# Sums of exponentials through GpSimd, and a normalised context made in layer 1, in a fused eight-part kernel

### What does this kernel compute?

```python
def _L3_xattn_ref(x, latents, ln1_w, ln1_b, ln2_w, ln2_b, Wq, Wkv, Wo):
    xn = _layernorm(x, ln1_w, ln1_b)
    latn = _layernorm(latents, ln2_w, ln2_b)
    q = latn @ Wq
    kv_input = jnp.concatenate([xn, latn], axis=1)
    kv = kv_input @ Wkv
    k, v = jnp.split(kv, 2, axis=-1)
    q, k, v = (heads(q), heads(k), heads(v))
    scale = 1.0 / np.sqrt(np.sqrt(DIM_HEAD))
    weight = jnp.einsum('bhld,bhnd->bhln', q * scale, k * scale)
    weight = jax.nn.softmax(weight.astype(jnp.float32), axis=-1).astype(weight.dtype)
    out = jnp.einsum('bhln,bhnd->bhld', weight, v)
    out = out.transpose(0, 2, 1, 3).reshape(b, l, INNER)
    return out @ Wo
...
x = x + _L3_xattn_ref(ctx_1024, _layernorm(x, axis=-1), L3_xattn_ln1_w, ...)
```

### What does the change do?

GpSimd adds the twelve chunks' exponentials into four chunks, adds the latents' into the first of them, and one round of four matmuls with ones sums these four. The buffer for them, `EA`, lies over the weight matrices of the earlier layers, which are now one tile. The normalisation and weighting of the context leave VectorE in the last layer: GpSimd makes them during layer 1, in four passes per batch; SyncE loads each context, saves the normalised one to a buffer in HBM, and the last layer loads that. The reciprocal standard deviations are made before layer 1.

```diff
+        EA = mats[0:CK, 0:4 * UNIT].rearrange("p (c n) -> p c n", c=4)
...
+            def keep(b):
+                stand(sp, S("weighted1"), b + 1)
+                sp.dma_start(normal[bass.ds(b, 1), :, :, :].rearrange("a p c d -> p (a c) d"),
+                             NAT[:, :, :]).then_inc(S("normal_saved"), 16)
+                stand(sp, S("normal_saved"), 16 * (b + 1))
...
+            context(0, NAT[:, :, :], "nat_in1")
             with sp.Fori(0, NB // 2 - 1) as i:
                 for par in (0, 1):
                     b = 2 * i + par + 2
                     stand(sp, S("ct_used1"), b - 1)
                     transposed(b, CTS[1][par], f"ct_in1{par}")
+                    keep(b - 2)
+                    context(b - 1, NAT[:, :, :], "nat_in1")
...
-                context(b, NAT[:, :, :], "nat_in3")
+                sp.dma_start(NAT[:, :, :], normal[bass.ds(b, 1), :, :, :].rearrange("a p c d -> p (a c) d"))\
+                  .then_inc(S("nat_in3"), 16)
...
+                def normalise(b):
+                    stand(pool, S("nat_in1"), 16 * (b + 1))
+                    for k, (by, op) in enumerate((
+                            (cmv[:, bass.ds(b * CH, CH), 0:1].to_broadcast([CK, CH, D]), ALU.subtract),
+                            (crs[:, bass.ds(b * CH, CH)].rearrange("p (c a) -> p c a", a=1)
+                             .to_broadcast([CK, CH, D]), ALU.mult),
+                            (w1B[0:CK, :].rearrange("p (a d) -> p a d", a=1).to_broadcast([CK, CH, D]), ALU.mult))):
+                        pool.tensor_tensor(NAT[:, :, :], NAT[:, :, :], by, op).then_inc(S("normal1"), 1)
+                        stand(pool, S("normal1"), 3 * b + k + 1)
+                    pool.tensor_tensor(NAT[:, :, :], NAT[:, :, :],
+                                       b1B[0:CK, :].rearrange("p (a d) -> p a d", a=1).to_broadcast([CK, CH, D]),
+                                       ALU.add).then_inc(S("weighted1"), 1)
...
                 with pool.Fori(1, NB // 2) as i:
                     for par in range(2):
+                        if layer == 1:
+                            normalise(2 * i + par - 2)
                         stand(pool, S(f"s_ready{layer}"), TILES_B * (2 * i + par - 1))
                         build(2 * i + par, par)
...
+            def add_exponentials(u, up):
+                if not (isinstance(u, int) and u == 0):
+                    stand(pool, S("summed3"), u)
+                stand(pool, S("exp_made3"), 3 * u + 2)
+                pool.tensor_tensor(EA, SU[0:CK, up, 0:4, :], SU[0:CK, up, 4:8, :], ALU.add).then_inc(S("part_added3"), 1)
+                stand(pool, S("exp_made3"), 3 * u + 3)
+                stand(pool, S("part_added3"), 2 * u + 1)
+                pool.tensor_tensor(EA, EA, SU[0:CK, up, 8:12, :], ALU.add).then_inc(S("part_added3"), 1)
+                stand(pool, S("part_added3"), 2 * u + 2)
+                pool.tensor_tensor(EA[0:NQ, 0, :], EA[0:NQ, 0, :], SU[0:NQ, up, CH, :], ALU.add).then_inc(S("added3"), 1)
...
-                    keys_queries(2 * i + par, par)
+                    b = 2 * i + par
+                    keys_queries(b, par)
+                    add_exponentials(2 * b - 2, 0)
+                    values(b, par)
+                    add_exponentials(2 * b - 1, 1)
...
                     for c in cs:
-                        pe.matmul(o[:, 0:UNIT], V3[0:size(c), par, c, :], SU[0:size(c), up, c, :],
-                                  start=(c == 0), stop=(c == chunks - 1))
-                    for c in cs:
-                        at = QUAD * (c % 4)
-                        mm = pe.matmul(PS[at:at + 1, 3, 0:UNIT], ones[0:size(c), 0:1], SU[0:size(c), up, c, :],
-                                       start=(c < 4), stop=(c == CH or 9 <= c < CH))
+                        mm = pe.matmul(o[:, 0:UNIT], V3[0:size(c), par, c, :], SU[0:size(c), up, c, :],
+                                       start=(c == 0), stop=(c == chunks - 1))
+                    if p == 0:
+                        sums(u, up)
...
+                def sums(u, up):
+                    stand(pe, S("sums_out3"), u + PRIME)
+                    stand(pe, S("added3"), u + 1)
+                    for m in range(4):
+                        mm = pe.matmul(PS[QUAD * m:QUAD * m + 1, 3, 0:UNIT], ones[0:CK, 0:1], EA[:, m, :],
+                                       start=True, stop=True)
+                    mm.then_inc(S("summed3"), 1)
...
-                        act.wait_ge(S("weighed3"), u + WEIGHED)
+                        act.wait_ge(S("summed3"), u)
...
+                    if not first and not last:
+                        act.wait_ge(S("added3"), u)
                     copies(range(4))
...
-                    if prep and s % 2 == 0:
-                        weight(cnt, b + 1)
-                    if s % 2 == 1 and not (isinstance(b, int) and b >= NB - 2):
-                        normalise(cnt, b + 2)
...
-                normalise(cnt, 0)
-                weight(cnt, 0)
-                normalise(cnt, 1)
```

More of the change, by code:

```diff
@@ L139, in mark @@
         return self.base + self.k
-MARKS = 34
+MARKS = 32
 class Ring:
@@ L167, in blocks_per, with megakernel @@
     return (FF1, FF2)[which] // 128
-def megakernel(nc, A, scratch, out):
+def megakernel(nc, A, scratch, normal, out):
     ctx = ExitStack()
@@ L196, in megakernel @@
         rstd = sb("rstd", [NQ, NB])
[L199 to L202, removed]
+        mats = sb("mats", [D, (12 + 11) * D])
+        wq = [mats[:, 2 * i * D:(2 * i + 2) * D].rearrange("p (a d) -> p a d", a=2) for i in range(2)]
+        wk = [mats[:, (4 + 2 * i) * D:(6 + 2 * i) * D].rearrange("p (a d) -> p a d", a=2) for i in range(2)]
+        wv = [mats[:, (8 + i) * D:(9 + i) * D] for i in range(2)]
+        wo = [mats[:, (10 + i) * D:(11 + i) * D] for i in range(2)]
         COLS = ["bq0", "bq1", "bq2", "bk0", "bk1", "bk2", "bv", "bf", "bi", "bc", "in_c", "w1", "b1", "w2", "b2"]
@@ L208, in megakernel @@
         grow = sb("grow", [1, 2, NEXP])
-        TW = sb("TW", [D, 11, D])
+        TW = mats[:, 12 * D:23 * D].rearrange("p (n d) -> p n d", d=D)
         SUB = sb("SUB", [128, 3, T])
@@ L431, in _ @@
                     transposed(b, CTS[1][par], f"ct_in1{par}")
+                    keep(b - 2)
+                    context(b - 1, NAT[:, :, :], "nat_in1")
+            keep(NB - 2)
+            context(NB - 1, NAT[:, :, :], "nat_in1")
+            keep(NB - 1)
             sp.wait_ge(S("ct_used1"), NB)
@@ L519, in queries @@
                 build(1, 1)
+                if layer == 1:
+                    pool.wait_ge(S("w_l3s"), 16 * 4)
+                    pool.wait_ge(S("crs_made"), 1)
                 with pool.Fori(1, NB // 2) as i:
                     for par in range(2):
+                        if layer == 1:
+                            normalise(2 * i + par - 2)
                         stand(pool, S(f"s_ready{layer}"), TILES_B * (2 * i + par - 1))
                         build(2 * i + par, par)
+                if layer == 1:
+                    normalise(NB - 2)
+                    normalise(NB - 1)
             load(colat["bv"], column(A["L0_xattn_bv"]), "w_l0")
@@ L627, in _ @@
             pool.wait_ge(S("moe_done"), 2)
-            pool.wait_ge(S("w_l3s"), 16 * 4)
             pool.wait_ge(S("xn_ready"), 8)
@@ L644, in keys_queries, with values @@
                                  Q3[:, :, bass.ds(b * NQ, NQ)]).then_inc(S("v3_ready"), 1)
+            def values(b, par):
                 if not isinstance(b, int):
@@ L648, in keys_queries @@
                     .then_inc(S("v3_ready"), 1)
-                stand(pool, S("values_made3"), b + 1)
+                stand(pool, S("nat_in3"), 16 * (b + 1))
                 pool.tensor_copy(V3[0:CK, par, 0:CH, :], NAT[:, :, :]).then_inc(S("v3_ready"), 1)
-            keys_queries(0, 0)
-            keys_queries(1, 1)
+            def add_exponentials(u, up):
[8 more added lines that the diff above has]
+                pool.tensor_tensor(EA[0:NQ, 0, :], EA[0:NQ, 0, :], SU[0:NQ, up, CH, :], ALU.add).then_inc(S("added3"), 1)
+            for b in range(2):
+                keys_queries(b, b)
+                values(b, b)
+            add_exponentials(0, 0)
+            add_exponentials(1, 1)
             with pool.Fori(1, NB // 2) as i:
                 for par in range(2):
-                    keys_queries(2 * i + par, par)
+                    b = 2 * i + par
[3 more added lines that the diff above has]
+                    add_exponentials(2 * b - 1, 1)
+            for u in (UNITS - 2, UNITS - 1):
+                add_exponentials(u, u % 2)
         @block.tensor
@@ L857, in prepare @@
                         if g == 0:
-                            pe.wait_ge(S("values_made3"), b + 1)
+                            pe.wait_ge(S("nat_in3"), 16 * (b + 1))
                         for i in range(3):
@@ L887, in weigh @@
                         pe.wait_ge(S("v3_ready"), 4 * b + 4 + PRIME)
```

(13 more changed lines are left out.)

### What does the profiler show before the change?

How to read it: one execution, slowest core, us unless ns; L and a number is a source line. 1 busy time by engine, 2 the same in 40 slices (tenths; PEclk the granted TensorE clock), 3 DMA queues, 4 the chain that set the end, 5 groups by cost and what they waited for, 6 DMA issues and landing times.

```text
span 2102.1 us, 33446 instructions
## 1 busy us (share of the span) xinstructions
PE 1744.2 (83%) x11420; PEld 974.9 (46%) x11420; DVE 1440.9 (69%) x2550; ACT 1037.6 (49%) x1531; POOL 521.7 (25%) x269
## 2 busy tenths in 40 slices
PE   6999999699999794667767677775767999999997
PEld 3666566466666441334333333343333444444443
DVE  3666665265656434999999999996236787777752
ACT  3565566266666432555555555554234554444530
POOL 3000040000000001677666676675010000000000
PEclk9999999599999795888888878887687999999996
DMA  3101140000000003110110110100000000000000
GB/s 98 45 31 44 44 108 31 15 16 16 29 15 0 1 0 82 30 35 2 34 35 0 35 33 2 35 20 1 0 0 24 14 8 15 15 15 15 0 1 5
DMA packets 18620, 49.85 MB, mean 24 GB/s; under 512 B 3317, under 2 KB 10534, under 8 KB 18520
## 3 DMA queue, kind: packets, MB, share of 16 engines
q1 hardware_dynamic: 15496, 41.21, 6.0%
q0 software_dynamic: 3024, 7.40, 1.3%
HBM read 42.24 MB, written 6.37 MB: 23 GB/s over the span
## 4 chain that ended last, share of the span: by engine, by line
PE 62%; DVE 14%; issue 14%; ACT 4%; DMA 2%; POOL 2%; DVEq 1%; SPq 1%; ACTq 0%; POOLq 0%
PE PS L865 8%; PE TR L742 8%; PE PS L726 6%; DVE m L2076 4%; PE PS L1040 4%; PE PO L760 4%; PE PM L893 4%; PE PO L893 4%; PE PS L897 3%; PE PS L694 3%; PE PS L1257 2%; DVE VV L2080 2%; PE PS L689 2%; PE PM L1245 2%; DMA CT<-ctx_transposed 2%
## 5 line engine op out<-in xcount | busy, mean ns | idle before, releaser
L1040 PE MATMUL PS<-KTT,QP 128*128 128x500 f32 x336 | 242.5, 881 | 136.0 <-ACT ST L1563 118.1
L605 POOL TENSOR_SCALAR ST<-ST,limit 128x1500 f32<-128x1500 f32 x56 | 227.8, 4068 | 216.6 <-DVE limit L2140 216.6
L742 PE MATMUL TR<-ident,ST 112*125 112x112 f32 x1536 | 222.6, 281 | 1.5 <-issue 0.8
L742 PEld LDWEIGHTS TR<-ident,ST 112*125 112x125 f32 x1536 | 194.2, 191 | 61.0 <-issue 59.1
L1387 ACT ACTIVATE ST<-TR 125x448 f32<-125x448 f32 x256 | 138.8, 543 | 153.3 <-PE TR L742 153.3
L1040 PEld LDWEIGHTS PS<-KTT,QP 128*128 128x128 f32 x336 | 88.7, 279 | 258.0 <-issue 150.0
L2076 DVE MAX8 m<-VV 128x8 f32<-128x750 f32 x224 | 202.8, 926 | 0.0
L1378 ACT ACTIVATE ST<-ST,least_r 112x1500 f32<-112x1500 f32 x128 | 196.7, 1537 | 6.8 <-DVE least_r L1780 6.7
L609 POOL TENSOR_TENSOR ST<-ST 128x1500 f32<-128x1500 f32 x56 | 188.8, 3371 | 15.7 <-POOL ST L605 15.7
L1472 ACT ACTIVATE ST<-PS 125x448 f32<-125x448 f32 (+1 forms) x208 | 112.8, 544 | 155.6 <-PE PS L865 155.6
L865 PE MATMUL PS<-QP,KTT 128*125 128x448 f32 (+1 forms) x416 | 178.8, 567 | 4.0 <-ACT ST L1472 3.4
(11 more groups left out here) (331 smaller groups left out, 3028.2 us busy)
## 6 DMA issues: line engine op xcount, KB each, us to landing
NAT<-in_ctx SPq DMA_DIRECT2D x20, 750.0 KB
CT<-ctx_transposed SPq DMA_DIRECT2D x12, 750.0 KB, 10.5
ctx_transposed<-CT SPq DMA_DIRECT2D x8, 750.0 KB, 3.3
big<-in_L_ffn_W POOLq DMA_DIRECT2D x2, 2048.0 KB, 12.7
ST<-in_ctx SPq DMA_DIRECT2D x4, 750.0 KB
ST<-ctx_transposed SPq DMA_DIRECT2D x4, 750.0 KB, 4.4
big<-in_L_ffn_We POOLq DMA_DIRECT2D x2, 1024.0 KB, 13.5
ST<-in_L_xattn_Wkv SPq DMA_DIRECT2D x8, 128.0 KB, 2.6
```

The costliest lines, as they stand in the source:

```text
L605: pool.tensor_scalar(P[:, k % 2, :], SC[:, k % 2, :], limit[:, k % 2:k % 2 + 1], None, ALU.is_ge).then_inc(S("reached"), 1)
L742: mm = pe.transpose(TR[0:CK, (k + r) % 2, m * PAIR:(m + 1) * PAIR], RP[0:PAIR, k % RING, c * CK:(c + 1) * CK], ident[0:PAIR, 0:PAIR])
L1040: mm = pe.matmul(PS[:, n, 0:500], QP[:, par, 128 * j:128 * j + 128], KTT[:, par, n * 500:(n + 1) * 500], start=True, stop=True)
```

### How fast was the old version?

| | |
|---|---|
| time, median of 3 | 2099.99 us (2095.11 to 2100.63) |
| time of the profiled execution | 2103.91 us |
| its span in the profile | 2102.1 us |
| busy: PE | 1744.2 us (83%) |
| busy: DVE | 1440.9 us (69%) |
| busy: ACT | 1037.6 us (49%) |
| busy: POOL | 521.7 us (25%) |
| the chain that ended last | PE 62%, DVE 14%, issue 14%, ACT 4% |

### What did the forecast say?

The prediction took TensorE to bound the last layer. From 2100 us it took 41 for matmuls and 12 for the context's normalisation, and added 6 for slower VectorE and layer 1: 2053 us, range 2036 to 2074.

### Did it help?

The kernel now needs 1.3% less time.

The changed kernel takes 2071.29 us (median of 4, 2069.43 to 2073.08) against 2098.03 us before: a ratio of 0.9873, 95% interval 0.9855 to 0.9891, 26.7 us faster, where the forecast of 2053 us meant 45. Its profiled execution took 2069.43 us, with a span of 2067.0 us.

A forecast was written before the change was run, and what follows sets the result against it.

The forecast's parts named there:

- TensorE sets the last layer's pace, and each round of sums taken out shortens it: 41 us: Last layer: TensorE busy 434.79 of 440 us; two of three matmul rounds go, 2.56 us per unit, 41 us for 16.
- The context's normalisation off VectorE: 12 us: Last layer: loading normalised context ends TensorE's 8.47 us starting wait and shortens first units' delays, 12 us gained together.
- The wait of 8.5 us at the layer's start: Last layer's start: TensorE waited 8.47 us for VectorE's context normalisation; loading normalised context removes that wait.
- The terms beside it, put at 4 us: Last layer: two more pieces of context normalisation that delay the first units' maxima, an estimated 4 us gained.
- GpSimd's additions are hidden, since their result is wanted late: Last layer: 9 us of additions per unit fit a 27 us slot; result wanted after next unit's first four value matmuls.
- the 6 us allowed: Both layers: allowance of 6 us for VectorE slowing beside GpSimd and for layer 1's tight chain, TensorE 92% busy.
- The sign: Trace before the change: three VectorE maxima took 4.79 us during GpSimd's copies, read as VectorE seeming slower beside GpSimd.
- Layer 1 may become VectorE-bound by GpSimd's passes: Layer 1: GpSimd's passes slow VectorE's long scans by half, 8 batches lose 5 us each; slower overall given 0.04.

### Why the forecast had the direction and not the size

The main cause: the change gains 26.7 us because the context's normalisation off VectorE is worth 20.5 us alone, while the sums through GpSimd bring only about 5. The matmuls taken out were worth about 42 us, but GpSimd's additions and VectorE's maxima, both of which read two SBUF operands, exclude each other in time, and this gave about 36 of them back. Beside additions of 4.0 us the maxima went from 1.08 and 1.23 us on average to 2.96 and 2.06 us. With the additions cut to 8 of 448 columns, and all else kept, the kernel takes 2032.4 us; with them at full width 2071.3 us (ratios to the kernel before of 0.9702 and 0.9873, so 36 us; the times themselves are 39 us apart).

How late maxima cost TensorE time: they were not too much work for VectorE, which was still idle for 44 of 280 us in the middle of the last layer. But a unit's subtraction, exponentials and copies follow its maxima, and TensorE, which had not stopped there before, stood still for 21 of these 280 us, mostly until the maxima were joined and a PSUM bank was free.

- *TensorE sets the last layer's pace, and each round of sums taken out shortens it: 41 us.* Right for the kernel before. With the context part alone, and the sums as before, the kernel took 2074.7 us; with the context part, two rounds out and the additions cut to 8 columns 2032.4 us: 42 us. Two slots (the work of one batch) fell from 57.8 to 52.1 us.
- *The context's normalisation off VectorE: 12 us.* Right in kind, too small: alone it took the kernel from 2095.1 to 2074.7 us, 20.5 us. The wait of 8.5 us at the layer's start went as forecast. The terms beside it, put at 4 us, were 10.7 us in the traces: 5.5 us from the first score to the first turn of the maxima (the transposition on TensorE that follows a unit's maxima), 3.7 us in the first two slots, 1.5 us at the end. Before, the first maximum stood behind the second context's normalisation and began 11.3 us after the first score; in the changed kernel it begins 4.0 us after it.
- *GpSimd's additions are hidden, since their result is wanted late.* The result is early: TensorE waits 0.3 us for it in the whole run. But an engine does not only matter by when its result comes. This is the step that failed: the 6 us allowed for a VectorE that "seems slower" beside GpSimd were about 36 us. The sign was in the trace of before: three maxima beside 1.9 us of GpSimd's copies took 4.79 us, where three alone, at 1.1 us each, take 3.3; 1.5 of the 1.9 us were lost. Read as full exclusion, 9 us of additions a unit could cost VectorE up to 9 us a unit. With the context part alone VectorE was busy 172.6 of 280 us, so 17.8 us of each slot of 28.9, and in a slot of 26 it has some 8 us to spare: a slot near its limit.
- *Layer 1 may become VectorE-bound by GpSimd's passes (a fear, with the 6 us shared).* It did not. GpSimd was busy 94.5 of 320 us there and TensorE's busy time stayed at 301 us. VectorE's long scans there read PSUM, and kept their 1721 ns; before and after:

```profile
L1780 DVE CUSTOM_DVE_ANT_0 ST<-PS,MM 112x1500 f32<-112x1500 f32 x64 | 110.1, 1721 | 73.3 <-PE PS L726 73.3
...
L1849 DVE CUSTOM_DVE_ANT_0 ST<-PS,MM 112x1500 f32<-112x1500 f32 x64 | 110.1, 1721 | 73.8 <-PE PS L787 73.8
```

The sum with the sizes measured: 2098 - 42 - 20 + 36 = 2072 us, against 2071.3 us. It proves nothing by itself, since its terms are differences between these same runs. And that the time came to lie inside the forecast's range of 2036 to 2074 us was luck: had the context's part not brought 8 us more than forecast, it would have been about 2079 us.

Two more runs bear on the cause. With the sums through GpSimd alone, where VectorE also normalises in the last layer, the kernel is slower than before by 2.6% (2147.7 against 2095.1 us): the change gains only because its other half takes load off the engine that its first half holds up. And with one swap in VectorE's program, so that the first addition runs beside instructions with an input in PSUM, the changed kernel falls to 2049.6 us with the same work: 22 of the 36 us were a matter of what stood beside what. The rest is put down to the second addition, which still lay beside two maxima; that it can be moved too was not tried.

The Trainium skill, page "SBUF — State Buffer", section "SBUF: two separate sides", states that VectorE and GpSimd share a pair of ports that is locked for a whole instruction, by a GpSimd instruction on the one hand and, against one that reads SBUF, by a VectorE instruction with two SBUF inputs on the other. The traces here agree: a maximum that began within an addition ended 0.95 us after it, its full time alone being 1.08 us, and products and subtractions with one input in PSUM were not touched.

### What carries over to other kernels?

Before work goes to GpSimd, list what VectorE does at that time: here a VectorE instruction of 1.1 us with two SBUF inputs waited for the end of a GpSimd instruction of 4 us, and those with an input in PSUM didn't. Put the GpSimd work beside the latter; moving one VectorE subtraction ahead of the maxima was worth 22 us here. And "its result is wanted late" doesn't make work free: price also what it keeps VectorE from doing.

### What did the runs show of the hardware?

The exclusion goes both ways. In the changed kernel the latents' addition of 448 columns took 1.72 us on average and 1.12 us at the least, as it often began while a maximum was running; GpSimd's copies of 56 columns took 1.09 instead of 0.23 us there. Of two maxima in a row each stood behind GpSimd anew: in the slot shown above the first behind one addition, the second behind the latents' addition and two copies.

GpSimd's rate depends on its operands. In layer 1 a pass of 1536 columns with one statistic for each 128 columns took 2.76 us, one with a row of weights read anew for every chunk 3.45 us:

```profile
404.43 2.75 POOL L540 TENSOR_TENSOR NAT<-NAT,crs 125x1536 f32<-125x1536 f32 x1 [0.25 <-POOL NAT L540]
407.37 3.43 POOL L540 TENSOR_TENSOR NAT<-NAT,w1B 125x1536 f32<-125x1536 f32 x1 [0.18 <-POOL NAT L540]
```
